# Cross and self attention as one program: the second's first batch begun beside the first's last

### Which function is being tuned?

```python
def _L0_xattn_ref(q, k, v, Wq, bq, Wk, bk, Wv, bv, Wo, bo):
    qh, kh, vh = ...                       # 16 heads of 16
    scores = jnp.einsum('bhqd,bhkd->bhqk', qh, kh) * scale
    attn = jax.nn.softmax(scores, axis=-1)
    out = jnp.einsum('bhqk,bhkd->bhqd', attn, vh)
    return out.transpose(0, 2, 1, 3).reshape(B, LQ, D_MODEL) @ Wo + bo

def _L0_ffn_ref(X, ...):
    nx = _rmsnorm(X, g1)
    Q = (nx @ Wq.T)...;  Kc = nx @ Wkc.T;  Vc = nx @ Wvc.T
    attn = jax.nn.softmax(jnp.einsum('bhsd,btd->bhst', Q, Kc) * scale, axis=-1)
    X = X + jnp.einsum('bhst,btd->bhsd', attn, Vc)... @ Wo.T
    ...                                    # top-2 experts
x = x + jnp.tanh(g_xattn[0]) * _L0_xattn_ref(_layernorm(x), ctx_512, ctx_512, ...)
x = x + jnp.tanh(g_ffn[0]) * _L0_ffn_ref(_layernorm(x), ...)
```

### Which lines change?

Cross and self attention become functions that share one block, the PSUM banks and the unit matrix. The last cross batch calls the self attention at chosen steps (`side`): loads and gate early, statistics and normalization of batch 0 at steps 6 and 7, its projections at steps 8 to 12, and the scores of its first two units at steps 13 and 14. The last cross batch's output tasks O, T and W (`TAIL_AT`) run in the first self batch, in places that hold no other task, through the self attention's task bank. Several buffers of the self attention now lie in buffers of the cross attention that have been used up. The queue stores the last batch of `x1` between the first and the second self batch. The loop bodies of all other batches keep their work. The diff, cut; most of the full one only moves lines to another indentation.

```diff
-def cross_attention(nc, x, ctxT, g_xattn, wq, bq, wk, bk, wv, bv, wo, bo, identity, key_rows, x1):
+def cross_stage(nc, ctx, banks, side, x, ctxT, g_xattn, wq, bq, wk, bk, wv, bv, wo, bo, identity, key_rows, x1):
...
+    ps_s, ps_t, ps_o, ps_m = banks
...
+        def body(b, first=False, last=False):
+            if not last:
+                load_x(b + 1)
+            load_max(4 * b + 1, 1, first)
+            if last:
+                side["loads"](sp)
...
+    def store_last(sp):
+        sp.wait_ge(x1_ready, 2 * B)
+        sp.dma_start(one(x1_v, B - 1), x1_sb[:, :, :]).then_inc(x1_stored, 16)
+
+    def all_stored(sp):
+        sp.wait_ge(x1_stored, 16 * B)
...
+        body(B - 1, last=True)
+        side["norms"](pool)
+        add_bias(B - 1)
...
+                if last:
+                    side["scalar"](act, k)
...
-            copy_o(B - 1, 3, True)
-            for i in range(2):
-                task("T", i, B - 1)
+        copy_o(B - 1, 3, True)
+        tail["scalar"] = task
...
+                if last:
+                    side["vector"](dve, k)
...
-            for i in range(QT):
-                task("O", i, B - 1)
-            for i in range(2):
-                task("W", i, B - 1)
+        tail["vector"] = task
...
+                if last:
+                    side["tensor"](pe, k, had)
...
-            for kind, i in [("O", i) for i in range(QT)] + [("T", i) for i in range(2)] + [("W", i) for i in range(2)]:
-                in_turn(kind, i, B - 1)
+        tail["tensor"] = task
...
+STATS_AT, NORM1_AT = 6, 7
+SIDE = {8: ("X", 0), 9: ("X", 1), 10: ("K", 0), 11: ("Q", 0), 12: ("Q", 1)}
+SCORES_AT = [13, 14]
+TAIL_AT = {(0, "A"): ("O", 0), (2, "A"): ("O", 1), (2, "B"): ("O", 2), (3, "A"): ("O", 3), (4, "A"): ("T", 0),
+           (6, "A"): ("T", 1), (6, "B"): ("W", 0), (7, "B"): ("W", 1)}
...
+    was_probs, was_v, was_xn, was_key = (cross["free"][n] for n in ("probs", "v_aug", "xn", "key_init"))
...
+    x_s, x_t, ps_o, x_m = banks
+    ps_p, ps_m = x_t, x_m[:, 0, :]
+
+    def score_bank(v, a):
+        return x_s[:, a, :] if v % 2 == 0 else x_m[:, 1 + a, :]
...
+        def join():
+            cross["store_last"](sp)
+            cross["all_stored"](sp)
+
+        store_xf(0)
+        all_bodies(sp, body, join)
...
+                    if (lo, hi) == (0, 2) and TAIL_AT.get((u, place), " ")[0] == "T":
+                        cross["tail"]["scalar"](*TAIL_AT[u, place], B - 1, ps=ps_m)
...
+                if (lo, hi) == (0, 2):
+                    for (at, _), (kind, i) in TAIL_AT.items():
+                        if at == u and kind in "OW":
+                            cross["tail"]["vector"](kind, i, B - 1, ps=ps_m)
...
+        elif k == STATS_AT:
+            statistics(0)
+        elif k == NORM1_AT:
+            normalize(0)
...
+                if (lo, hi) == (0, 2) and (u, place) in TAIL_AT:
+                    kind, i = TAIL_AT[u, place]
+                    for s, v in last:
+                        pe.wait_ge(s, v)
+                    cross["tail"]["tensor"](kind, i, B - 1, None, ps=ps_m)
+                    last[:] = cross["freed"](kind, i, B - 1)
...
+        elif k in SIDE:
+            if k == min(SIDE):
+                pe.wait_ge(consts, 16 * 6)
+                for bank in range(3):
+                    held[bank] = cross["freed"](*had[bank])
+            task(*SIDE[k], 0, held[0])
+            held[0] = [freed(*SIDE[k], 0)]
+        elif k in SCORES_AT:
+            scores(-1, 5 + SCORES_AT.index(k), 1)
...
         @block.tensor
         def _(pe):
+            cross["tensor"](pe)
+            own["tensor"](pe)
```

More of the change, by code:

```diff
@@ L34 @@
 RMS_EPS = 1e-6
-def cross_attention(nc, x, ctxT, g_xattn, wq, bq, wk, bk, wv, bv, wo, bo, identity, key_rows, x1):
-    with ExitStack() as ctx:
[L49 to L165, removed]
[5 rows of a table removed]
[L171 to L212, removed]
@@ new lines, with cross_attention, self_attention @@
+CROSS = []
+def cross_attention(nc, *operands):
+    CROSS[:] = operands
+def self_attention(nc, *operands):
+    with ExitStack() as ctx:
+        banks = [ctx.enter_context(nc.psum_tensor("at_" + name, shape, F32)) for name, shape in
+                 (("ps_s", [P, S_BANKS, T]), ("ps_t", [P, T_BANKS, T]), ("ps_o", [P, T]), ("ps_m", [P, M_BANKS, T]))]
+        side = {}
+        cross = cross_stage(nc, ctx, banks, side, *CROSS)
+        own = self_stage(nc, ctx, banks, cross, side, *operands)
@@ L217, in _ @@
         def _(sp):
[L218 to L224, removed]
-            load_x(0, True)
-            for dst, src in ((ident, identity), (wk_sb, wk), (wv_sb, wv)):
-                sp.dma_start(dst[:, :], src).then_inc(consts, 16)
@@ L237, in load_pack @@
-            def load_pack(b, p, first=False):
-                if first and p == 0:
-                    sp.wait_ge(slabs_set, 3)
-                if p == 0:
-                    for split in (k_hi_ready, k_lo_ready):
-                        sp.wait_ge(split, 2 * b + 2)
-                if not first:
-                    sp.wait_ge(st_ready, 64 * b - 64 + 16 * p + 16)
-                for r, ks in enumerate((k_hi, k_lo, k_hi)):
-                    for a in range(2):
-                        lo = 32 * p + DK * a
-                        sp.dma_start(k_words[32 * r + DK * a:32 * r + DK * a + DK, HP * p + a:HP * p + HP:2, :],
-                                     ks[lo:lo + DK, :, :].bitcast(F32)).then_inc(pack_loaded[p], 16)
-                if p == 0:
-                    for split in (q_hi_ready, q_lo_ready):
-                        sp.wait_ge(split, 2 * b + 2)
-                for r, qs in enumerate((q_hi, q_hi, q_lo)):
-                    sp.dma_start(q_words[32 * r:32 * r + 32, 2 * p:2 * p + 2, :], qs[32 * p:32 * p + 32, :, :].bitcast(F32))\
-                      .then_inc(pack_loaded[p], 16)
@@ L257, in load_max @@
-            def load_max(n, p, first=False):
-                sp.wait_ge(m_hi_ready, n + 1)
-                sp.wait_ge(m_lo_ready, n + 1)
-                if not first:
-                    sp.wait_ge(st_ready, 16 * n - 48)
-                for r, m in ((96, m_hi), (98, m_lo)):
-                    for i in range(2):
-                        sp.dma_start(q_words[r:r + 2, 2 * p + i, :], m[2 * i:2 * i + 2, :].bitcast(F32))\
-                          .then_inc(m_loaded[p % 2], 16)
-            def body(b, first=False, last=False):
-                if not last:
-                    load_x(b + 1)
-                load_max(4 * b + 1, 1, first)
-                if not first:
-                    load_pack(b, 3)
-                    sp.wait_ge(xbias_ready, b - 1)
-                    sp.dma_start(x_res[:, :, :], one(x_v, b - 1)).then_inc(xres_loaded, 16)
-                load_max(4 * b + 2, 2, first)
-                if not last:
-                    load_pack(b + 1, 0)
-                if not first:
-                    sp.wait_ge(x1_ready, 2 * b)
-                    sp.dma_start(one(x1_v, b - 1), x1_sb[:, :, :]).then_inc(x1_stored, 16)
-                load_max(4 * b + 3, 3, first)
-                if not last:
-                    load_pack(b + 1, 1)
-                    load_max(4 * b + 4, 0)
-                    load_pack(b + 1, 2)
@@ L287, in _ @@
-            for p in range(PACKS):
-                load_pack(0, p, True)
-            load_max(0, 0, True)
-            body(0, first=True)
-            with sp.Fori(1, B - 1) as b:
-                body(b)
-            body(B - 1, last=True)
-            sp.wait_ge(xbias_ready, B - 1)
-            sp.dma_start(x_res[:, :, :], one(x_v, B - 1)).then_inc(xres_loaded, 16)
-            sp.wait_ge(x1_ready, 2 * B)
-            sp.dma_start(one(x1_v, B - 1), x1_sb[:, :, :]).then_inc(x1_stored, 16)
-            sp.wait_ge(x1_stored, 16 * B)
+            cross["sync"](sp)
@@ L300, in _ @@
+            own["sync"](sp)
         @block.gpsimd
         def _(pool):
-            pool.memset(neg_half[:, :], -0.5).then_inc(gp_set, 1)
-            pool.memset(v_aug[:, :, :, :], 1.0).then_inc(gp_set, 1)
-            pool.memset(tick[:, :], 0.0).then_inc(gp_set, 1)
-            pool.wait_ge(gp_set, 3)
-            def bear_wait(n):
-                pool.tensor_tensor(tick[:, n:n + 1], tick[:, 0:1], tick[:, 0:1], ALU.add)
-            def deviation(b, first=False):
-                pool.wait_ge(mv_done, QT * b + QT)
-                if not first:
-                    pool.wait_ge(xn_ready, QT * b)
-                bear_wait(1)
-                pool.tensor_scalar(veps[:, :], mv[:, :, 1], LN_EPS, None, ALU.add).then_inc(rstd_step, 1)
-                pool.wait_ge(rstd_step, 2 * b + 1)
-                pool.tensor_tensor(rstd[:, :], veps[:, :], neg_half[:, :], ALU.pow).then_inc(rstd_step, 1)
@@ L321, in add_bias @@
-            def add_bias(b):
-                pool.wait_ge(xres_loaded, 16 * b + 16)
-                pool.wait_ge(x1_ready, 2 * b)
-                for t in range(QT):
```

(258 more changed lines are left out.)

1511 lines of the change are left out of this document (996 added, 515 removed), and 10 rows, old and new, of the table TASKS.

### What did one profiled run look like?

One profiled execution on the slowest core, in us unless ns is written; L12 is line 12 of the kernel. 1 busy time (PEld: TensorE's weight loads), 2 busy tenths in 40 slices (PEclk: granted clock), 3 DMA queues, 4 the chain that ended last, 5 costly groups with the idle time before them and its releaser, 6 DMA issues. The chain is left out here.

```text
span 1382.6 us, 23751 instructions
## 1 busy us (share of the span) xinstructions
PE 1160.2 (84%) x6564; PEld 727.2 (53%) x6565; DVE 904.5 (65%) x1999; ACT 673.4 (49%) x1465; POOL 313.2 (23%) x563
## 2 busy tenths in 40 slices
PE   4899999999999999984888998999736947999980
PEld 2344545454545454531456555566525736888860
DVE  4878777777777777701777766666566744666655
ACT  2266666666666666550555655555413423444430
POOL 1001010101001010003432123300007882444440
PEclk9699999999999999996999999999958988999995
DMA  4323232323232322102112321222388872333329
GB/s 118 68 41 77 60 77 66 75 68 72 61 85 62 84 62 62 40 31 82 47 61 93 108 70 67 91 77 78 110 242 299 263 218 81 102 98 100 98 79 362
DMA packets 111478, 139.38 MB, mean 101 GB/s; under 512 B 14529, under 2 KB 92097, under 8 KB 111425
## 3 DMA queue, kind: packets, MB, share of 16 engines
q1 hardware_dynamic: 102592, 116.50, 30.6%
q0 software_dynamic: 6528, 17.90, 3.3%
q10 hardware_dynamic: 2304, 4.33, 0.8%
HBM read 69.80 MB, written 45.30 MB: 83 GB/s over the span
## 5 line engine op out<-in xcount | busy, mean ns | idle before, releaser
L489 DVE TENSOR_REDUCE xa_row_max<-xa_ps_s 128x1 f32<-128x512 f32 x512 | 329.4, 686 | 140.1 <-PE xa_ps_s L600 138.9
L386 ACT ACTIVATE xa_probs<-xa_ps_t 128x512 f32<-128x512 f32 x512 | 285.2, 596 | 182.8 <-PE xa_ps_t L611 181.6
L600 PE MATMUL xa_ps_s<-xa_k_slab,xa_q_slab 96*128 96x512 f32 x512 | 247.5, 489 | 15.6 <-DVE xa_row_max L489 7.9
L611 PE MATMUL xa_ps_t<-xa_q_slab,xa_k_slab 100*128 100x512 f32 x512 | 210.4, 414 | 3.3 <-ACT xa_probs L386 3.3
L600 PEld LDWEIGHTS xa_ps_s<-xa_k_slab,xa_q_slab 96*128 96x128 f32 x512 | 99.8, 195 | 178.6 <-DVE xa_row_max L489 151.2
L1034 DVE TENSOR_REDUCE sa_neg_max<-sa_ps_s 128x1 f32<-128x512 f32 x128 | 82.4, 685 | 87.9 <-PE sa_ps_s L1174 87.9
L623 PE MATMUL xa_ps_o<-xa_probs,xa_v_aug 128*32 128x512 f32 x1024 | 136.4, 604 | 1.1 <-ACT xa_probs L386 0.9
L611 PEld LDWEIGHTS xa_ps_t<-xa_q_slab,xa_k_slab 100*128 100x128 f32 x512 | 97.0, 191 | 27.8 <-ACT xa_probs L386 15.3
L309 POOL TENSOR_TENSOR xa_tick<-xa_tick 128x1 f32<-128x1 f32 x40 | 7.7, 192 | 451.1 <-PE xa_ps_o L623 373.1
L982 ACT ACTIVATE sa_probs<-sa_ps_s,sa_neg_max 128x512 f32<-128x512 f32 x128 | 87.3, 692 | 3.0 <-DVE sa_neg_max L1034 3.0
L1146 PEld LDWEIGHTS sa_ps_p<-sa_ident,sa_probs 128*128 128x128 f32 x512 | 55.5, 141 | 49.7 <-issue 34.8
(11 more groups left out here) (204 smaller groups left out, 2260.4 us busy)
## 6 DMA issues: line engine op xcount, KB each, us to landing
mo_x_rows<-rows_x_scratch SPq DMA_DIRECT2D x72, 129.0 KB, 2.1
xa_k_slab<-xa_k_hi SPq DMA_DIRECT2D x128, 64.0 KB, 2.4
xa_q_slab<-xa_q_hi SPq DMA_DIRECT2D x64, 128.0 KB, 2.3
mo_x_rows<-x_tok_scratch SPq DMA_DIRECT2D x16, 512.0 KB, 6.2
mo_stage<-in_w13T SPq DMA_DIRECT2D x9, 512.0 KB, 5.4
xa_xt<-in_x SPq DMA_DIRECT2D x8, 512.0 KB, 3.4
xa_k_slab<-xa_k_lo SPq DMA_DIRECT2D x64, 64.0 KB, 2.3
xa_q_slab<-xa_q_lo SPq DMA_DIRECT2D x32, 128.0 KB, 2.4
```

Of the source, the lines that this page charges most:

```text
L386: act.activation(probs[:, i % 8, :], ps_t[:, i % T_BANKS, :], ACT.Exp, scale=DK ** -0.5).then_inc(exp_done, 1)
L489: dve.tensor_reduce(row_max[:, par, t, c:c + 1], ps_s[:, i % S_BANKS, :], AX.X, ALU.max).then_inc(max_done, 1)
L600: pe.matmul(ps_s[:, i % S_BANKS, :], q_slab[0:96, 2 * p + c // 2, t * P:(t + 1) * P], k_slab[0:96, HP * p + c, :], start=True, stop=True). ...
L611: pe.matmul(ps_t[:, i % T_BANKS, :], k_slab[0:100, HP * p + h, c * P:(c + 1) * P], q_slab[0:100, 2 * p + h // 2, :], start=True, stop=True ...
```

### How fast was the old version?

| | before |
|---|---|
| median of 3 runs | 1386.4 us (1384.33 to 1390.8) |
| the profiled execution, its own time | 1384.47 us |
| its span in the profile | 1382.6 us |
| TensorE busy (matmul) | 1160.2 us, 84% |
| VectorE busy | 904.5 us, 65% |
| ScalarE busy | 673.4 us, 49% |
| GpSimd busy | 313.2 us, 23% |

### What was expected?

The prediction took the end to be set by a chain through TensorE, idle or slow at the border: 45.3 - (15.7 - 1.5) - 4.5 - 1 = about 25.5 us gained, 1386.4 to 1361 us, range 1352 to 1370 us.

### What happened to the run time?

The edit saved 1.7% of the run time.

The changed kernel takes 1363.07 us (median of 4 runs, 1361.43 to 1364.35); the kernel before took 1387.14 us on the same chip (4 runs; the 1386.4 us above is the median of the first three). The ratio is 0.9827, with a 95% interval of 0.9809 to 0.9846. The profiled execution took 1361.43 us, with a span of 1359.6 us.

A forecast was written before the change was run, and what follows sets the result against it.

The forecast's parts named there:

- 45.3 us of the border: Between the last cross-attention output copy and the first self-attention exponential: this wait of 45.3 us is removed.
- 14.2 us for TensorE work that moves into busier stretches: Last cross batch and first self batch: 15.7 us of moved TensorE work, less 1.5 us taken up by idle time.
- 4.5 us for waits on a shared bank: First self batch: output tasks share one PSUM bank and wait for VectorE in order, adding 4.5 us.
- 1 us for a store: Between the first self batches: the x1 store ahead of the load of batch 3 adds 1 us.
- The exponentials can follow the last copy directly.: At the border: statistics, projections and two units of scores are made earlier, in the last cross batch's second half.
- The front: Last cross batch's second half, TensorE busy 16.24 of 19.20 us: idle 3 us take up perhaps 1.5 us of moved work.
- The tail: First self batch, TensorE busy 32.39 of 35.29 us: nearly all moved work extends the span, plus 4.5 us of bank waits.
- The rival: First self batch: eight output tasks and five projections hold the bank 3 us each, 39 us, about 1396 us; slower: 0.03.

### Why was the prediction right?

The kernel was forecast at 1361 us, in a range of 1352 to 1370, and takes 1363.07. The forecast let 45.3 us of the border vanish, charged 14.2 us for TensorE work that moves into busier stretches, 4.5 us for waits on a shared bank and 1 us for a store, and so gained 25.5 us. The main cause is the one it named: the self attention's first exponential no longer waits behind a chain that starts after the cross attention's last output. Before, 45.91 us lay between the start of the last output copy and that exponential; now 0.48. Most of it was waiting or slow clock: TensorE's 23.47 us of work in it, at a granted clock of 0.67, come to 15.7 us at full clock, an estimate. In the 15.58 us in which the kernel before stored the last output, ended the block, read the first batch again and normalized it, TensorE was busy for 0.01 us; in the 17.12 us after that it made 28 matmuls at a granted clock of 0.63. Undoing this alone shows its size: with only the projections and first scores put back behind the last value product, the kernel took 1373.66 us (ratio to the kernel before 0.9891, against 0.9827 for the change), and with the normalization put back as well 1380.83 us (0.9941). These two steps take back about two thirds of the gain.

- **"The exponentials can follow the last copy directly."** Right: 622.54 and 623.02 us.
- **The front (normalization, projections and first scores of the self attention) fits into the second half of the last cross batch, but its TensorE work is paid for.** Right, and charged too dear. The half grew from 23.28 to 26.77 us, 3.49 us, for work that occupied TensorE for 10.26 us when it stood alone at a clock of 0.88 (24 of its 28 matmuls lie in that half; the first four start 0.93 us ahead of it). TensorE's idle time there shrank by 2.46 us, not by the 1.5 allowed. Its busy time grew by only 5.95, though the rows of those 24 matmuls add up to 8.50 us: some of what had counted as busy gave room. The Trainium skill (Perfetto Trace Analysis, the note under its title) calls matmul busy time a bad metric of how close a kernel is to its limit, because matmuls are pipelined; these two numbers agree with it.
- **The tail (the last cross batch's output tasks) extends the first self batch by its full work, and by waits for one bank.** Right. The batch took 12.82 us longer, 8.97 more busy and 3.85 more idle; the forecast had allowed 4.5 us for waits. So the gaps hid nothing. With the tail moved to the border, through three banks, it cost 8.28 us, the batch fell back to 36.97 us, and the kernel took 1358.03 us (ratio 0.9783). A batch whose TensorE was busy for 33.91 of 36.82 us had no gaps that a tail of TensorE work could use. The Trainium skill (Perfetto Trace Analysis, "Matmuls") advises rotating independent matmul groups through different PSUM banks; the one task bank in this batch cost 4.5 us in three waits, and in three banks the four first turns followed each other within 2.1 us. How much of the 4.39 us between the two places (12.67 and 8.28) is the bank, and how much the clock of 0.83 at the batch's start, was not separated.
- **One microsecond for the store and the reload between the batches.** Not needed: the store was issued at 673.26 us, the next load at 676.21, and the statistics that use it stood at 680.19 without a wait in front of them.
- **A cost that was missing: the early loads.** The seven loads of the self attention, issued ahead of the last pack of heads, held that pack up by 3.57 us. TensorE waited 1.51 us for it and then worked at a granted clock of 0.50 for a while (574 to 576 us), and the last cross batch lost 3.31 us between its copies at steps 0 and 4. With the loads put behind the pack it got them back, and the kernel took 1357.43 us (ratio 0.9780).
- **A cost that was mostly not the change's: the start.** The first output copy came 2.96 us later (81.19 against 78.23 us). By the first projections of the queries 0.32 us were lost, beside a gate's load and activation that the change puts ahead of them. Then four of those matmuls took 3.54 us instead of 1.95, and the granted clock rose from 0.50 to 1.00 only at about 68 us instead of 60. Four other kernels with the same start took 1.95 or 1.96 us for the four matmuls and made the copy at 79.25 to 79.76 us. So 1.4 to 1.9 us of the 2.96 belong to this execution and not to the change; why the matmuls were slow in it, at a granted clock given as 1.00, is open. The other 1.0 to 1.5 us are not tied to the change either: in those four kernels TensorE's first matmul already started at 12.60 to 12.79 us, behind a load, against 11.91 in the changed kernel and 11.75 before.

The sum by the two traces: 45.43 us won at the border and 0.90 up to the first turned probabilities; lost 3.49 in the cross half, 12.82 in the first self batch, 3.31 by the early loads, 2.96 at the start and 0.8 behind the first self batch. That is 23.0 us of span, against the forecast's 25.5. The forecast charged 19.7 us (14.2, 4.5 and 1) for the moved work, which cost 15.4 with the 0.90 us set against it, and nothing for the loads and the start, which cost 6.27. That these two errors nearly cancel is luck: the total is better than its terms. The rival, in which every task of the border waits 3 us for a single bank and the kernel ends at 1396 us, fell: the longest wait for a bank was 2.0 us.

### What carries over to other kernels?

At a border between two stages, ask of each part whether its engine works or waits: a chain of small steps with the main engine idle (here 15.58 us with 0.01 us of matmuls) can be hidden beside a stage that has room; the clock was 0.63 in the part that waited for it and 1.00 where the same work ran in that stage. Work of the engine that bounds the next stage is not hidden by spreading it there: spread through one bank it cost 12.67 us here, done at once through three banks 8.28. Early loads for the next stage belong behind the transfers that the present stage still waits for, since one queue issues them in order (3.31 us here, more than twice the wait of 1.51 us that they caused).

### What did the runs show of the hardware?

- The clock can fall at a short pause. In the changed kernel TensorE sat idle for 2.05 us ahead of its scores at 624.53 us, and the granted clock, 1.00 until then, was 0.50 from 625 to 627; over 626.53 to 640.00 it was 0.83, and a turn of eight tiles took 1.61 us there and 1.09 later. It also was 0.50 from 574 to 576 us, behind a pause of 1.51 us. The length of the last pause alone does not settle it: in the kernel before, TensorE paused for 1.40 us ahead of 660.24 us and for 1.78 ahead of 663.15, and the granted clock was 1.00 from 658 to 670.
- The same 28 matmuls of the front took 10.26 us of busy time at a granted clock of 0.88, behind the last value product, and 13.54 us at 0.65, behind a wait for the normalization. TensorE's two levels are 1.2 and 2.4 GHz; the Trainium skill (TensorE: Matmul & The Clock Gate, Part 1) says that the clock gate follows how busy the engine has been, and these two runs agree.
- Issuing a load occupies the queue: seven in a row took it 3.57 us (561.03 to 564.60), about half a microsecond each, though the first use of one, the statistics, came at 585.62.
